# Layer 0's own rows: where the bias is added and which engine copies them out of PSUM

**Profiler page.** One profiled execution on the slowest core, in us unless ns is written; L12 is line 12 of the kernel. 1 busy time (PEld: TensorE's weight loads), 2 busy tenths in 40 slices (PEclk: granted clock), 3 DMA queues, 4 the chain that ended last, 5 costly groups with the idle time before them and its releaser, 6 DMA issues. The chain is left out here.

```text
span 1055.1 us, 11588 instructions
## 1 busy us (share of the span) xinstructions
PE 865.3 (82%) x2910; PEld 485.4 (46%) x2910; DVE 726.2 (69%) x2345; ACT 438.5 (42%) x1295; POOL 588.2 (56%) x621
## 2 busy tenths in 40 slices
PE   4589979999986988989999898866999827585685
PEld 2143444433355766746666456333544423232232
DVE  3698986403439998747789992577999712866573
ACT  3576978311113544535444335455653521010010
POOL 3001601357777777267777700777776047777773
PEclk9789999999987999989999989799998958697989
DMA  9998999957888988468886611688766156676763
GB/s 351 414 399 325 357 425 328 299 142 233 266 273 275 311 273 296 160 198 239 239 232 206 196 39 51 187 243 236 212 195 204 41 127 170 177 201 199 204 181 116
DMA packets 83919, 243.15 MB, mean 230 GB/s; under 512 B 19366, under 2 KB 21830, under 8 KB 79753
## 3 DMA queue, kind: packets, MB, share of 16 engines
q0 software_dynamic: 43440, 144.40, 47.0%
q1 hardware_dynamic: 32892, 84.33, 21.4%
q10 hardware_dynamic: 7516, 13.63, 3.6%
HBM read 195.47 MB, written 53.66 MB: 236 GB/s over the span
## 5 line engine op out<-in xcount | busy, mean ns | idle before, releaser
L1240 POOL DMA_INDIRECT arena<-T,arena x452 | 466.7, 1032 | 266.9 <-DMA T<-arena 120.4
L844 PE MATMUL psum<-arena,misc 128*128 128x512 f32 (+3 forms) x388 | 200.9, 636 | 12.8 <-DVE arena L1619 7.7
L816 PE MATMUL psum<-arena 128*128 128x264 f32 (+1 forms) x832 | 205.4, 391 | 2.2 <-ACT arena L942 2.2
L816 PEld LDWEIGHTS psum<-arena 128*128 128x128 f32 (+1 forms) x832 | 156.5, 193 | 61.8 <-issue 24.9
L703 PE MATMUL psum<-misc,arena 128*128 128x128 f32 (+1 forms) x520 | 85.9, 291 | 107.6 <-ACT arena L926 57.3
L1619 DVE TENSOR_TENSOR arena<-arena 128x512 f32<-128x512 f32 (+3 forms) x226 | 149.5, 688 | 1.2
L703 PEld LDWEIGHTS psum<-misc,arena 128*128 128x128 f32 (+1 forms) x520 | 63.9, 148 | 153.3 <-ACT arena L926 73.6
L895 PE MATMUL psum<-arena 128*128 128x512 f32 (+1 forms) x208 | 109.1, 673 | 19.1 <-ACT arena L939 19.1
L926 ACT ACTIVATE arena<-arena 128x512 f32<-128x512 f32 x104 | 85.0, 818 | 66.8 <-DVE arena L1489 29.4
L1429 DVE FIND_INDEX8 arena<-arena 128x8 uint32<-128x674 f16 x130 | 111.0, 855 | 0.0
L844 PEld LDWEIGHTS psum<-arena,misc 128*128 128x128 f32 (+3 forms) x388 | 71.0, 200 | 80.1 <-issue 45.8
(11 more groups left out here) (149 smaller groups left out, 1021.9 us busy)
## 6 DMA issues: line engine op xcount, KB each, us to landing
arena<-in_adj SPq DMA_DIRECT2D x25, 1663.5 KB, 12.1
T<-arena SPq DMA_DIRECT2D x75, 260.0 KB, 3.8
arena<-T,arena POOLq DMA_INDIRECT x452, 4.0
T<-arena ACTq DMA_DIRECT2D x25, 256.0 KB, 9.3
XV<-in_x SPq DMA_DIRECT2D x1, 6400.0 KB, 26.3
XV<-arena ACTq DMA_DIRECT2D x25, 256.0 KB, 3.7
PW<-arena POOLq DMA_DIRECT2D x5, 1024.0 KB, 25.2
arena<-in_x SPq DMA_DIRECT2D x1, 3072.0 KB, 18.2
```

What stands on the lines that cost most here:

```text
L816: last = e.matmul(p_wh_of(l, s)[0:n, a, :], ht[:, k, 0:n], WL[l][:, k, a, :], start=k == 0, stop=k == 3)
L844: e.matmul(p_num[s % 3].rearrange("p (a o) -> p a o", a=2), ident[0:m, :], halves(GB[0:m, BASE[l, s] + of[n][0], :])[:, :, 0:HALF], start= ...
L1240: e.indirect_dma_start(GB[0:n, BASE[l, s] + k, 0:ROW], None, dr["T"][l], bass.IndirectOffsetOnAxis(ap=(IDP if l else IDX)[0:n, t, k:k + 1] ...
```

**Old kernel.**

- median of 3 runs: 1057.03 us
- profiled execution: its own time, and span: 1057.37 us, 1055.1 us
- TensorE busy: 865.3 us (82%)
- VectorE busy: 726.2 us (69%)
- ScalarE busy: 438.5 us (42%)
- GpSimd busy: 588.2 us (56%)
- own rows on TensorE (matmuls of line 742, 208 records): 96.1 us
- own rows on ScalarE (line 973, 26 copies): first starts at 206.2 us, last at 303.4 us, 598 ns each

**Computes.**

```python
h = jnp.maximum(_layernorm(x), 0.0)
deg = jnp.sum(mask, axis=1, keepdims=True)
agg = mask @ h / jnp.maximum(deg, 1.0)
self_f = h @ W_self + b_self
nb_f = agg @ W_nb + b_nb
out = jnp.concatenate([self_f, nb_f], axis=-1) @ W_comb + b_comb
x = x + relu(out)
```

**Modification.** The bias matmul per tile goes. One matmul of 128 rows puts the bias on every partition of a PSUM bank, and ScalarE copies that once to `BIAS` in SBUF. VectorE, in place of ScalarE, takes each own row tile out of PSUM, adds `BIAS` and writes the buffer that the DMA stores. VectorE does 8 tiles before it waits for the node lists, and the others at the head of steps 0 to 5, by `own_rows_by`. `FIRST_XV` goes from 7 to 6.

```diff
--- before.py
+++ after.py
@@ -56,7 +56,7 @@
...
 NS = 32
-FIRST_XV = 7
+FIRST_XV = 6
 NX = 5
 
 PAIRS = {1: 0, 2: 0, 3: 0, 4: 1, 5: 2, 6: 2, 7: 3, 8: 3, 14: 6}
@@ -453,6 +453,8 @@
     Y = [take(D) for _ in range(2)]
     assert at[0] <= g["arena_words"], at[0]
 
+    BIAS = Y[0]
+    AHEAD_OF_LISTS, ROWS_AT_LISTS = 8, 10
     p_t, p_small, p_bias = psum[:, 1, :], psum[:, 5, :], psum[:, 7, :]
     p_rows = [psum[:, 1, :], psum[:, 4, :]]
     p_prep, p_own = [psum[:, 5, :], psum[:, 6, :]], [psum[:, 2, :], psum[:, 3, :]]
@@ -525,6 +527,10 @@
     def adds_ahead(s):
 
         return sum(max(len(additions(t)), 1) + (SLOTS[t] > 1 and filled(t, 1) < P) for t in ORDERS[0][:s])
+
+    def own_rows_by(issued):
+
+        return min(NT, ROWS_AT_LISTS + issued * 5 // 14)
 
     def wait_num_read(e, l, s):
 
@@ -731,16 +737,14 @@
             n = rows(t)
             if s == 0:
                 e.wait_ge(S["bank_out"], bank("mix", 1, 3) + 1)
-                e.wait_ge(S["b3"], 3 * 16)
-                e.wait_ge(S["setup"], SETUP["ones16"])
                 e.wait_ge(S["ht"], 4 * NT)
             if s < 2:
                 e.wait_ge(S["own_row"], NT - 1 + s)
             else:
                 e.wait_ge(S["v_row"], s - 1)
             for k in range(4):
-                e.matmul(p_own[s % 2][0:n, :], ht_of(t, t)[:, k, 0:n], W0[1][:, k, :], start=k == 0, stop=False)
-            e.matmul(p_own[s % 2][0:n, :], ones16[0:3, 0:n], B3[0:3, :], start=False, stop=True).then_inc(S["own_self"], 1)
+                last = e.matmul(p_own[s % 2][0:n, :], ht_of(t, t)[:, k, 0:n], W0[1][:, k, :], start=k == 0, stop=k == 3)
+            last.then_inc(S["own_self"], 1)
 
         def do(job):
             if job[0] == "turn":
@@ -761,6 +765,10 @@
                 e.wait_ge(S["bias_row"], 1)
                 e.matmul(p_before, UPPER, KIND, start=True, stop=True)
                 e.matmul(p_count, g["ones"], KIND, start=True, stop=True).then_inc(S["counts"], 1)
+        e.wait_ge(S["b3"], 3 * 16)
+        e.wait_ge(S["setup"], SETUP["ones16"])
+        e.wait_ge(S["bank_out"], bank("turn", 3, 3) + 1)
+        e.matmul(p_prep[1], ones16[0:3, :], B3[0:3, :], start=True, stop=True).then_inc(S["bias_mm"], 1)
         for s in range(NT):
             own_self(s)
 
@@ -964,13 +972,6 @@
 
         def own_self(s):
             t = ORDERS[0][s]
-            n = rows(t)
-            e.wait_ge(S["own_self"], s + 1)
-            if s < 2:
-                wait_out(e, "tout", NT - 2 + s)
-            else:
-                wait_out(e, "vout", s - 2)
-            e.activation(WO[s % 2][0:n, 0:D], p_own[s % 2][0:n, :], ACT.Copy).then_inc(S["v_row"], 1)
             e.wait_ge(S["v_row"], s + 1)
             start_pieces(e, f"vout{s % 2}", t, lambda a, b: dr["XV"][t * P + a:t * P + b, 0:D], lambda a, b: WO[s % 2][a:b, 0:D])
 
@@ -1082,6 +1083,9 @@
                 last = e.activation(mrow[0:1, a * (HALF + 8):a * (HALF + 8) + HALF], p_t[0:1, a * HALF:(a + 1) * HALF], ACT.Copy)
             last.then_inc(S["mrow"], 1)
 
+        e.wait_ge(S["scan"], NT)
+        e.wait_ge(S["bias_mm"], 3)
+        e.activation(BIAS, p_prep[1], ACT.Copy).then_inc(S["bias_out"], 1)
         for s in range(NT):
             own_self(s)
         score_weights_out(0)
@@ -1440,6 +1444,22 @@
         go(rnk, 10)
 
 
+        def biased():
+
+            for s, t in enumerate(ORDERS[0]):
+                n = rows(t)
+                if s == 0:
+                    e.wait_ge(S["bias_out"], 1)
+                e.wait_ge(S["own_self"], s + 1)
+                if s < 2:
+                    wait_out(e, "tout", NT - 2 + s)
+                else:
+                    wait_out(e, "vout", s - 2)
+                e.tensor_tensor(WO[s % 2][0:n, 0:D], p_own[s % 2][0:n, :], BIAS[0:n, :], ALU.add).then_inc(S["v_row"], 1)
+                yield
+
+        own_rows, issued = biased(), 0
+        go(own_rows, AHEAD_OF_LISTS)
         e.wait_ge(S["lists_in"], 16)
         lists = LR[:, :, 0:NK]
         place(e.tensor_scalar(EMPTY, lists, 0.0, float(N + 2), ALU.is_equal, ALU.mult))
@@ -1523,6 +1543,8 @@
             go(nrm)
             if r < NT:
                 t, base = ORDERS[0][r], BASE[0, r]
+                issued += SLOTS[t]
+                go(own_rows, own_rows_by(issued) - own_rows_by(issued - SLOTS[t]) if r else own_rows_by(issued) - AHEAD_OF_LISTS)
                 wait_gather(e, 0, r)
                 e.tensor_copy(IDP[:, t, 0:SLOTS[t]], GB[:, base:base + SLOTS[t], D]).then_inc(S["moved"], 1)
                 go(nrm)
```

**Estimate beforehand.** GpSimd's gather chain, with VectorE beside it from about 313 us, was taken as the bound. A shorter store wait and a first tile some 1.5 us sooner were summed to 1 to 2 us saved: 1055.5 us, range 1050 to 1060.

**After the run.** New time over old: 1.0046, so close to no change.

The changed kernel took 1065.59 us (median of 20 runs, 1062.8 to 1071.32), the kernel before, in 20 runs beside it, 1060.5 us (1056.05 to 1065.64). The ratio is 1.0046, with a 95% interval of 1.0029 to 1.0063: slower by about 5 us.

What follows compares the result with a forecast made beforehand.

Steps and rivals of the forecast that it cites:

- a wait of 0 to 1 us ahead of the first own-row gather: On GpSimd in layer 0: its 2.14 us wait for stored own rows was to shrink to 0 to 1 us.
- the last own row was to come some 4 us sooner: End of the own rows: the last one perhaps 4 us sooner, near 299 us, not 10 us sooner.
- the three slot gathers that no longer stand in front of the own-row gathers: GpSimd's gather queue: the first own-row gathers were to go three slots sooner.
- TensorE's saving: Own rows on TensorE: 26 bias matmuls of some 0.3 to 0.45 us removed, 8 to 12 us in all.
- VectorE's order brakes TensorE: Own rows: while VectorE waits for lists or adds slots, only two banks can fill, so some 4 us gained, not 10.
- VectorE was late, as feared: Steps 0 to 5: VectorE, held at its own rows by TensorE, might miss the gathers' landings; part of the 1065 us case.
- The strongest way to a slower time: Layer 0: last store 8 us later, moved-up own-row gathers hold GpSimd for it, about 1065 us; no chance of its own.
- GpSimd's queue bounds this stage: Layer 0's gathers: GpSimd's chain sets the end, VectorE beside it from about 313 us; GpSimd has no room left.
- VectorE's copy: Own rows on VectorE: 26 added copies at about 0.7 us, 18 us in all, falling where VectorE idles.

**Why the prediction was wrong.**

It forecast 1055.5 us, 1 to 2 us saved; the kernel became about 5 us slower, ratio 1.0046. That is within the 1% to which the forecast gave 0.91, but the other way. Of the 10.1 us by which it missed 1065.59 us, 3.5 us come from its base, a median of three runs (1057.03 us, over 20 runs 1060.5 us); the rest is the effect, forecast as a gain of 1.5 us and measured as a loss of 5.1 us.

**The main cause.** The change moves the first own-row gathers from step seven to step six, ahead of three slot gathers, while the own rows reach DRAM hardly any sooner. GpSimd, whose queue of gathers paces layer 0, therefore stands 4.19 us ahead of the first own-row gather, where it stood 2.14 us, and only part of these 2.05 us is made up later: the last own-row gather starts 1.1 us later, counted from the first slot gather. With the move alone undone the wait was 0.67 us and the kernel as fast as before (1059.82 us, ratio 0.9998). With the move alone made, on the old bias matmul and ScalarE copy, the wait was 5.97 us, the time 1064.47 us and the ratio 1.0039. With step seven kept in the changed kernel and GpSimd held for 4.13 us at that place by memsets that nothing needs, the ratio was 1.0028 (1.0005 to 1.0052).

**The step that failed: a wait of 0 to 1 us ahead of the first own-row gather.** The forecast let the 2.14 us wait shrink because the last own row was to come some 4 us sooner. Two things were wrong in it. First, it counted the three slot gathers that no longer stand in front of the own-row gathers only as a gain, and at nothing in the wait, which they had been filling: at 0.95 us each and 0.30 us between them they are about 3.8 us. With its own 4 us the wait would have been 2.14 + 3.8 - 4 = 1.9 us, no real gain. Second, the 4 us did not come. Counted from the first slot gather, VectorE's last own row started 65.05 us behind it (306.79 - 241.74), and ScalarE's had started 65.95 us behind it (303.42 - 237.47): 0.9 us sooner. The first own-row gather started only 0.14 us sooner (74.20 against 74.34 us). The slot gathers in front of it ended 2.2 us sooner (70.00 us behind the start of the first, where it had been 72.20 us; the 53 that were left took a little longer each), and so the wait grew by 2.05 us in place of shrinking.

**Where TensorE's saving went.** Without the bias matmul a tile takes 3.43 us, not 3.95, which over 25 steps is 13 us. The forecast did foresee that VectorE's order brakes TensorE, but mis-sized it. TensorE stood 3.76 and 2.80 us while VectorE prepared the lists or added slots. In its first stand the granted clock fell, and the next row after the two that had been waiting kept VectorE waiting 5.81 us in place of 2.74; the windows of the changed kernel show it (PE busy first, clock third from the end):

```profile
240.00:245.00 5.00, 1.24 (x2) 0.50 (x2) 4.35 (x17) 0.00 (x0) 2.65 (x3) 0.76 0.78 220
245.00:250.00 5.00, 5.00 (x8) 2.08 (x7) 0.00 (x0) 0.00 (x0) 3.78 (x5) 0.56 0.90 303
270.00:275.00 5.00, 2.20 (x5) 0.85 (x4) 4.93 (x8) 0.00 (x0) 3.78 (x5) 0.83 0.68 172
275.00:280.00 5.00, 5.00 (x11) 2.10 (x10) 4.45 (x6) 0.00 (x0) 4.08 (x4) 0.83 0.88 287
```

The mean clock of 0.56 says that TensorE ran at 1.2 GHz, the lower of its two levels, for most of that stretch; from 205 us to the stand it had worked without a break at 2.4 GHz (1.00), and from 250 us it was at 1.00 again. The Trainium skill, "TensorE: Matmul & The Clock Gate", Part 1, says of the clock that "the default state is throttled, and activity releases the throttle". In this stretch the trace agrees: the clock falls in a stand, and comes back to 1.00 as TensorE works on.

**VectorE was late, as feared, but that was not the loss.** Before step 0 it took five own rows one by one, as TensorE made them, and began the step at 264.78 us, 23.0 us behind the first slot gather, where it had begun 18.7 us behind it. In all it waited 37.3 us for TensorE's own rows. By step five it waited for a gather again (0.89 us), and step six began 75.47 us behind the first slot gather, where it had begun 75.43 us behind it. With own-row gathers from step seven this same part cost nothing that could be measured (1059.82 us). The strongest way to a slower time in the forecast (own rows' stores late, GpSimd held) named the right place, and that its 1065 us is the measured time is luck: it had the last store come 8 us later than before. It needed no late store: one that is hardly sooner is enough once the gathers move up.

**What was right.** GpSimd's queue bounds this stage, and TensorE's saving is off its path. 113 slot gathers and 26 own-row gathers at about 1.04 us, with 0.30 us between them, make some 186 us of the 191 us. VectorE's copy took 0.69 us, as forecast. With the bias left out and ScalarE copying, own rows were done 14 us sooner (counted from the first slot gather), and the stage shrank by no more than about the old wait: 2.2 us with own-row gathers from step six, 1.1 us from step seven, and neither kernel was measurably faster than before (0.9990, 0.9987). The Trainium skill, "DMA: Bandwidth & Descriptors", section "SWDGE vs HWDGE vs iDMA", says that GpSimd's own cores compute the descriptors of the DMAs that it issues. That agrees with GpSimd being busy 1042 ns per slot gather here (mean of 452).

**What stays open.** Against the kernel before, the stage of layer 0 grew by 1.1 us in the changed kernel's trace, by 2.3 us with the move alone and by 2.3 us with step seven and the pause, while the medians rose by 5.1, 4.1 and 2.5 us. So the direction is shown, but part of the size is not placed. The intervals are 4 to 6 us wide, so part of it may be chance.

The 10.5 us between the two profiled spans hold more than the change. Of these, 4.3 us lie ahead of the first slot gather and are not the change's: with only the gathers moved, the kernel before has the same search instructions and ended its search as late as the changed kernel. The stage has 1.1 us, and 3.1 us lie in layer 1, which took 205.1 to 209.0 us in the seven traces (before, changed and the five variants). That difference arises at layer 1's head, where TensorE's granted clock fell. The first matmul that sums layer 1's gathered rows started 10.23 us behind layer 1's first gather before (463.38 - 453.15) and 13.41 us behind it in the changed kernel (471.92 - 458.51):

```profile
463.38 2.05 PE L844 MATMUL psum<-arena,misc 128*128 128x512 f32 x2 [2.28 <-DVE arena L1619]
```

```profile
471.92 1.10 PE L852 MATMUL psum<-arena,misc 128*128 128x512 f32 x2 [2.32 <-DVE arena L1641]
```

Over the seven traces this delay goes from 8.59 us where layer 1 was shortest, by way of 11.75 to 11.79 us in four traces with 207.4 to 207.9 us, to 13.41 us where it was longest. Two of these four are kernels that did not wait at all, so the delay follows no edit made here. It goes with the level of the clock (numbers in the last section), which no run set on purpose; whether the clock falls there by chance, or the end of layer 0 has a part in it, was not tested.

**What to carry to other kernels.**

A gather that waits for a store belongs behind as many independent gathers as fit until the store lands; moving it up is safe only once a trace shows the store landing sooner, counted from the same event, and even then it gained nothing here. The gathers that it overtakes are not only a gain: they had been filling the wait. When work goes to an engine whose program also waits for others, sum its handoffs (each wait for a bank, each stretch in which it does something else) before counting the producer's saving. And compare a traced stage from a common event, since an untouched stretch ahead of it can differ by more than the effect.

**What the runs showed of the hardware.**

The search, untouched by the change, ended about 4.5 us apart in two traces. With the DMA engines full (share 1.01 from 150 to 160 us before), one wait of ScalarE for a store of a neighbour row took 1.83 us in the trace before and 4.62 us in the one after. That is 2.8 us of the difference; 1.6 us of it was there already, and the search made up none of it. Before and after, around 150 us:

```profile
154.42 0.60 ACT L961 ACTIVATE arena<-psum 128x512 f32<-128x512 f32 x1 [1.83 <-DMA T<-arena]
```

```profile
158.82 0.60 ACT L969 ACTIVATE arena<-psum 128x512 f32<-128x512 f32 x1 [4.62 <-DMA T<-arena]
```

TensorE's clock fell near the start of layer 1 in all seven traces, at different times, with the same instructions there. From 5 us ahead of layer 1's first gather to 20 us behind it the mean granted clock was 0.93 in the trace with the shortest layer 1 (205.05 us), 0.80 in that of before (205.83 us) and 0.73 in the five others (207.41 to 208.97 us). In the changed kernel's trace it went from 1.00 to 0.50, the level of 1.2 GHz, at about 457.6 us. From 453 us on TensorE had worked there through short matmuls, with no idle time above 0.65 us between them. A group of 16 matmuls shortly behind the fall took 3.43 us, where the same group had taken 1.92 us before:

```profile
453.95 1.92 PE L777 MATMUL psum<-arena 128*128 128x16 f32 x16
```

```profile
460.86 3.43 PE L785 MATMUL psum<-arena 128*128 128x16 f32 x16
```
